# Weight roundings and a norm's bias in PSUM, with new steps for the layers behind attention, in a two-block transformer kernel

### What does this kernel compute?

```python
x = _layernorm(x + _L0_attn_ref(x, Wq, Wk, Wv, Wo, bo))   # 16 heads of 64, causal softmax
x = _layernorm(x + _L0_ffn_ref(x, W1, b1, W2, b2))
x = _layernorm(x + _L1_attn_ref(x, qkv_w, ...))           # rounded weights and activations
x = _layernorm(x + _L1_ffn_ref(x, Wg, bg, W1, b1, W2, b2))  # 16 experts, one per token, 128 slots each

def _quantize(W):                       # in _L0_ffn_ref, for W1 and W2
    gamma = jnp.mean(jnp.abs(W))
    return jnp.clip(jnp.round(W / (gamma + EPS)), -1.0, 1.0)
h = jax.nn.relu(x @ Wq1.T + b1)
out = h @ Wq2.T + b2
```

### What does the change do?

Four things are changed.

- `quantise` no longer frees the sums' bank first. It rounds in that bank instead of in the SBUF tile `rounded`, which is gone, and frees it when the last rounding is done.
- `norm(g,1)` copies the bias `pb_b` into columns 128 to 255 of the bank of `down(g)` for groups 0 to 2, and `third(g)` reads it there. Group 3 reads it from SBUF as before.
- `total` has 16 columns instead of 4, so each group has its own.
- Step numbers in all five tables are new.

```diff
-POOL_AT = ((311, 320), (357, 452), (420, 477), (458, 567))
+POOL_AT = ((311, 356), (361, 425), (425, 479), (460, 569))
...
         def quantise():
             fill = wait_full(dve, "sums")
-            dve.tensor_scalar(t.gamma[:], bank(fill)[:, 0:2], 1.0 / (FF * D), EPS, ALU.mult, ALU.add)\
-                .then_inc(t.tail_free[fill.bank], 1)
-            wait_free(dve, "sums")
+            c.step(dve.tensor_scalar(t.gamma[:], bank(fill)[:, 0:2], 1.0 / (FF * D), EPS, ALU.mult, ALU.add))
             c.step(dve.reciprocal(t.inv_gamma[:], t.gamma[:]))
+            rounded = bank(fill)
             for k, (w, q) in enumerate(((m.ffn_w1[:].rearrange("p a n -> p (a n)"), t.w1q), (m.ffn_w2[:], t.w2q))):
-                c.step(dve.tensor_scalar(t.rounded[:], w, t.inv_gamma[:, k:k + 1], ROUND, ALU.mult, ALU.add))
-                c.step(dve.tensor_scalar(t.rounded[:], t.rounded[:], -ROUND, 1.0, ALU.add, ALU.min))
-                last = dve.tensor_scalar(q[:], t.rounded[:], -1.0, None, ALU.max)
+                c.step(dve.tensor_scalar(rounded, w, t.inv_gamma[:, k:k + 1], ROUND, ALU.mult, ALU.add))
+                c.step(dve.tensor_scalar(rounded, rounded, -ROUND, 1.0, ALU.add, ALU.min))
+                last = dve.tensor_scalar(q[:], rounded, -1.0, None, ALU.max)
                 if k == 0:
                     c.step(last)
             last.then_inc(t.quantised, 1)
+            dve.wait_ge(t.quantised, 1)
+            dve.sem_inc(t.tail_free[fill.bank], 1)
...
             c.step(dve.tensor_tensor(t.r[g][:], bank(fill).rearrange("p (a n) -> p a n", n=D), x, ALU.add))
+            if n == 1 and g < GROUPS - 1:
+                dve.wait_ge(t.early, 16 * 3)
+                c.mark(dve.tensor_copy(bank(fill)[:, D:2 * D], t.pb_b[:]))
             statistics(dve, c, t, t.r[g], n, g, bank(fill), None if n else t.off_ready)
...
             x = t.x3[g][:, :, 0:D]
-            dve.wait_ge(t.early, 16 * 3)
+            fill = FILLS["down", g, 0]
+            if g < GROUPS - 1:
+                bias = bank(fill)[:, D:2 * D]
+            else:
+                dve.wait_ge(t.early, 16 * 3)
+                bias = t.pb_b[:]
             for k in range(4):
                 last = dve.scalar_tensor_tensor(x[:, k, :], t.r[g][:, k, :], t.rstd[:, 1, 4 * g + k:4 * g + k + 1],
-                                                t.pb_b[:], ALU.mult, ALU.add)
+                                                bias, ALU.mult, ALU.add)
```

More of the change, by code:

```diff
@@ L255 @@
 POOL_STAGES = (("second", 0), ("scatter", 0))
-PE_AT = ((292, 292, 292, 298, 300, 303, 304, 305, 305, 305, 305, 306, 318, 319, 322, 367, 382), (296, 299, 300, 308, 311, 311, 312, 313, 313, 314, 314, 314, 323, 342, 357, 352, 383), (315, 315, 317, 320, 322, 324, 326, 327, 327, 327, 328, 333, 341, 347, 374, 385, 397), (339, 340, 340, 344, 358, 358, 364, 365, 367, 368, 378, 381, 418, 429, 450, 405, 432))
-ACT_AT = ((296, 301, 303, 304, 305, 306, 318, 325, 391, 328), (306, 310, 312, 313, 313, 314, 325, 333, 386, 347), (325, 327, 328, 328, 329, 331, 331, 332, 396, 374), (336, 343, 351, 354, 362, 390, 410, 415, 436, 442))
-DVE_AT = ((291, 295, 296, 296, 301, 303, 306, 315, 320, 387, 321), (295, 306, 306, 306, 308, 314, 314, 342, 361, 410, 353), (314, 316, 320, 322, 328, 328, 334, 346, 378, 430, 377), (339, 342, 354, 376, 376, 377, 382, 431, 448, 444, 444))
-POOL_AT = ((311, 320), (357, 452), (420, 477), (458, 567))
-ONCE_AT = (288, 289, 292, 290, 295, 296, 315, 323, 335, 334, 356, 351, 277, 454)
+PE_AT = ((292, 292, 292, 298, 300, 303, 304, 305, 305, 305, 305, 306, 318, 319, 322, 371, 385), (296, 299, 300, 309, 311, 311, 312, 313, 313, 314, 314, 314, 324, 351, 361, 356, 386), (315, 315, 316, 320, 322, 323, 326, 327, 326, 327, 328, 333, 341, 344, 368, 385, 394), (339, 340, 340, 342, 358, 362, 364, 367, 367, 376, 378, 381, 403, 431, 447, 402, 434))
+ACT_AT = ((296, 301, 303, 304, 305, 306, 318, 325, 391, 328), (306, 310, 312, 313, 313, 314, 325, 339, 390, 351), (325, 327, 328, 328, 329, 331, 331, 332, 396, 374), (336, 343, 351, 354, 361, 389, 397, 414, 437, 444))
+DVE_AT = ((291, 295, 296, 296, 301, 303, 306, 315, 321, 387, 325), (295, 306, 306, 306, 308, 314, 314, 343, 353, 417, 358), (314, 318, 322, 324, 330, 330, 336, 348, 384, 427, 376), (339, 342, 365, 376, 376, 377, 378, 427, 449, 440, 440))
+POOL_AT = ((311, 356), (361, 425), (425, 479), (460, 569))
+ONCE_AT = (288, 289, 292, 289, 295, 296, 315, 326, 338, 333, 356, 351, 279, 454)
 WIDE = ()
@@ L426, in __init__ @@
         self.slotu = keep("slotu", [P, TILES], U32)
-        self.total = keep("total", [P, 4])
+        self.total = keep("total", [P, TILES])
         self.eps = keep("eps", [P, 1])
@@ L443, in __init__ @@
         self.x1t = [at(f"x1t{i}", w + 4096 + 2048 * i, [P, 2, G], F16) for i in range(2)]
-        self.rounded = at("rounded", w + 8192, [P, FF])
         self.spread = at("spread", w + 8192, [1, 4, P])
@@ L615, in share @@
 def share(dve, c, t, g):
-    c.step(dve.tensor_reduce(t.total[:], t.ex[:, 4 * g:4 * g + 4, :], AX, ALU.add))
-    dve.reciprocal(t.x3[g][:, :, D + 1], t.total[:]).then_inc(t.shared, 1)
+    s = slice(4 * g, 4 * g + 4)
+    c.step(dve.tensor_reduce(t.total[:, s], t.ex[:, s, :], AX, ALU.add))
+    dve.reciprocal(t.x3[g][:, :, D + 1], t.total[:, s]).then_inc(t.shared, 1)
 def scatter(pool, t, k):
@@ L1358, in third @@
             dve.wait_ge(t.mean_ready, g + 1)
-            fill = FILLS["down", g, 0]
             statistics(dve, c, t, x, 2, g, bank(fill), t.off_ready)
```

### What does the profiler show before the change?

How to read it: one execution, slowest core, us unless ns; L and a number is a source line. 1 busy time by engine, 2 the same in 40 slices (tenths; PEclk the granted TensorE clock), 3 DMA queues, 4 the chain that set the end, 5 groups by cost and what they waited for, 6 DMA issues and landing times.

```text
span 850.3 us, 26452 instructions
## 1 busy us (share of the span) xinstructions
PE 771.2 (91%) x10839; PEld 508.2 (60%) x10839; DVE 620.6 (73%) x1446; ACT 672.8 (79%) x902; POOL 641.6 (75%) x402
## 2 busy tenths in 40 slices
PE   5789989999999999999999999999999997866386
PEld 2345556566656665666666666666667765664286
DVE  5788768787777777677777767776678385787586
ACT  4366888999999999999999999999998895422164
POOL 5356778898989889988989898988989776244324
PEclk9799999999999999999999999999999998777588
DMA  6232142223123211412051214123351100170262
GB/s 183 59 52 44 28 99 65 61 67 64 30 55 85 45 38 39 107 27 51 21 107 27 52 44 94 17 51 72 69 119 21 21 15 1 39 237 13 62 205 79
DMA packets 86915, 54.55 MB, mean 64 GB/s; under 512 B 39796, under 2 KB 83192, under 8 KB 86662
## 3 DMA queue, kind: packets, MB, share of 16 engines
q1 hardware_dynamic: 85046, 49.79, 25.6%
q10 hardware_dynamic: 720, 1.57, 0.6%
q0 software_dynamic: 1024, 1.45, 0.5%
HBM read 15.47 MB, written 4.23 MB: 23 GB/s over the span
## 4 chain that ended last, share of the span: by engine, by line
PE 66%; DVE 18%; ACT 9%; issue 5%; DMA 1%; DVEq 0%; POOLq 0%; ACTq 0%
PE psum L792 12%; PE psum L795 11%; PE psum L748 8%; PE psum L818 8%; PE psum L822 6%; PE psum L820 6%; ACT prob L1065 5%; DVE part_max L1211 5%; PE psum L756 1%; ACT kq L1037 1%; DVE kq L1193 1%; PE psum L794 1%; PE psum L716 1%; PE psum L717 1%; PE psum L718 1%
## 5 line engine op out<-in xcount | busy, mean ns | idle before, releaser
L1527 POOL TENSOR_TENSOR prob_lo<-prob,prob_hi 128x1024 f16<-128x1024 f32 (+1 forms) x320 | 582.5, 1846 | 123.9 <-ACT prob_hi L1070 95.3
L1211 DVE TENSOR_REDUCE part_max<-psum 128x2 f32<-128x1024 f32 (+1 forms) x320 | 332.2, 1060 | 85.4 <-PE psum L748 52.4
L1065 ACT ACTIVATE prob<-psum 128x1024 f32<-128x1024 f32 (+1 forms) x320 | 284.1, 888 | 62.0 <-PE psum L795 59.7
L1070 ACT ACTIVATE prob_hi<-prob 128x1024 f16<-128x1024 f32 (+1 forms) x320 | 297.2, 929 | 10.2
L818 PE MATMUL psum<-values,prob_hi 128*128 128x65 f16 x2176 | 233.6, 194 | 1.2 <-POOL prob_lo L1527 1.1
L792 PE MATMUL psum<-high 128*128 128x512 f16 (+3 forms) x640 | 224.5, 351 | 8.0 <-DMA mixed<-shift 1.5
L820 PE MATMUL psum<-values,prob_hi 128*128 128x64 f16 x2176 | 231.7, 192 | 0.0
L822 PE MATMUL psum<-values,prob_lo 128*128 128x65 f16 x2176 | 231.6, 195 | 0.0
L818 PEld LDWEIGHTS psum<-values,prob_hi 128*128 128x128 f16 x2176 | 199.5, 98 | 42.9 <-issue 20.4
L795 PE MATMUL psum<-mixed 65*128 65x512 f16 (+3 forms) x640 | 221.2, 350 | 0.0
L820 PEld LDWEIGHTS psum<-values,prob_hi 128*128 128x128 f16 x2176 | 201.0, 97 | 11.8 <-issue 0.3
(11 more groups left out here) (223 smaller groups left out, 931.5 us busy)
## 6 DMA issues: line engine op xcount, KB each, us to landing
high<-kq SPq DMA_DIRECT2D x128, 128.0 KB
mixed<-kq SPq DMA_DIRECT2D x64, 128.0 KB
ew<-in_L_ffn_W SPq DMA_DIRECT2D x32, 256.0 KB, 5.0
expert_rows<-zero SPq DMA_DIRECT2D x1, 1040.0 KB, 7.0
xe<-expert_rows SPq DMA_DIRECT2D x4, 260.0 KB, 5.1
prob<-in_L_attn_x SPq DMA_DIRECT2D x4, 256.0 KB, 4.3
mixed<-shift SPq DMA_DIRECT2D x64, 1.0 KB
eb<-in_L_ffn_b SPq DMA_DIRECT2D x1, 1024.0 KB, 4.8
```

The lines of the kernel that those rows point to most:

```text
L1065: act.activation(m.prob[i % PROB_RING][:, 0:u.width], src, ACT.Exp, scale=EXP_SCALE)\
L1070: act.activation(m.prob_hi[i % HI_RING][:, 0:u.width], m.prob[i % PROB_RING][:, 0:u.width], ACT.Copy)\
L1211: last = dve.tensor_reduce(m.part_max[:, g % 2, :, r, c:c + 1], src[:, :, col:col + width], AX, ALU.max)
L1527: pool.tensor_tensor(m.prob_lo[i % LOW_RING][:, c], m.prob[i % PROB_RING][:, c], m.prob_hi[i % HI_RING][:, c], ALU.subtract).then_inc(low, 1)
```

### How fast was the old version?

| | us |
|---|---|
| three runs | 847.82, 848.14, 851.04 |
| median | 848.14 |
| profiled execution | 852.44 |
| its span, first to last instruction | 850.3 |
| TensorE, VectorE, ScalarE, GpSimd busy | 771.2, 620.6, 672.8, 641.6 |
| mean granted TensorE clock | 0.951 |

### What did the forecast say?

TensorE was taken to bound the kernel, with stretches where other engines decide. Terms -5.1 - 2.4 - 0.9 + 0.3 + 0.25 + 1.3 = -6.6 us took the 848.14 median to 841.5, range 839.0 to 845.5.

### Faster or slower?

Change in run time: -1.2%.

| kernel | runs | median us | least to most |
|---|---|---|---|
| before, all its runs in the experiments | 68 | 849.9 | 845.1 to 855.8 |
| changed, first comparison | 4 | 839.5 | 838.0 to 842.2 |
| changed, second comparison (`after_again`) | 6 | 840.9 | 839.0 to 844.5 |

The ratio to the kernel before was 0.9877, with a 95% interval of 0.9849 to 0.9905, and in the second comparison 0.9909 (0.9880 to 0.9937). All ten runs of the changed kernel have a median of 840.3 us. So the change takes 9.6 us off by these medians, some 1.1% (by the two ratios 10.4 and 7.7 us); the forecast was 6.6 off and 841.5.

The account below looks back on a forecast made before the run.

Parts of the forecast that it names:

- Part 1: Group 0's third norm: bias in PSUM removes 5.38 us of wait, one copy adds 0.25; net -5.1 us.
- Part 2: TensorE behind the hole, 706.62 to 712.0 us: full clock instead of half, -2.4 us (0 to -2.7).
- Rival A: TensorE's clock stays low from 701.5 us despite the shorter wait: -4.2 us, 843.9; chance 0.1.
- Rival C: The third norm's four still wait with bias in PSUM, so nothing is removed: 849.3 us; chance 0.04.
- Parts 3 and 4: TensorE: `project(2,2)` one step earlier, -0.9 us; `up(2,1)` and `up(2,2)` re-sorted, +0.3 at most; group 2's copy +0.25.
- Part 5: TensorE: `gate(1)` moved between `turn(3,0)` and `up(3,0)`, where nothing is idle; `count(1)` gives back 0.5; net +1.3 us.
- Part 6: GpSimd: `scatter(1)` moves ahead of `second(2)`; queue free in time by 0.9 us, so 0; from above 2.0.
- B: Group 3's third norm, bias still in SBUF, waits for `second(2)` on GpSimd: up to +2.0, 843.5 us; chance 0.12.
- D: Late slots(1) delay GpSimd's queue and make the kernel slower: at 776.2, +4.4 us, 852.5; chance 0.04.
- Part 7: VectorE: the weights' six roundings through PSUM take 4.1 us instead of 6.0, worth nothing on the path.

Follow-up runs that it names:

- one_input: Kernel before with group 0's four third-norm instructions reading one SBUF tensor, bias left out; the four took 6.31 us for 6.52; ran once, 849.4 us.
- split_low: Kernel before with each GpSimd `prob_lo` of nine units around group 0's third norm written as eight pieces; ratio 1.0002 (0.9976 to 1.0028).
- round_only: Kernel before with only the roundings of the two feed-forward weights going through PSUM; ratio 1.0017 (0.9990 to 1.0045).

### Why the prediction came out as it did

The time lay in its range, and the direction and the main step were right. Of the 9.6 us, 3.0 are more than forecast. That the time is off by 1.2 only is luck: the base of 848.14, a median of three runs, lay 1.8 below that of the 68.

**Part 1** (wait -5.1, copy 0.25): -5.22 in A, copy 0.295. Right, to 0.1 us. Its reason was half right: `one_input` shows that one SBUF tensor is enough to wait. What it concluded, that a PSUM operand ends the wait, held for all that met a `prob_lo`: group 0's four and the first of group 1's. The rest of the 12 had none beside them.

**Part 2** (clock -2.4): -2.57 in the pair and 1.4 to 2.6 by the run. Rival A is out: the hole of 0.37 us is followed by 1.00. That the clock stays because the hole is short is not the whole reason, as `split_low` shows. Rival C is out with part 1.

**Parts 3 and 4** (-0.9 and +0.3, group 2's copy +0.25): `r` of norm(2,0) came 0.76 earlier and the copy cost 0.18. But at the good clock C is 25.48 with the new steps and 25.16 with the old, so by norm(2,1) the 0.76 is given back and 0.3 more. As parts of the sum they nearly cancel: +0.5 in place of -0.35.

**Part 5** (+1.3): +1.31 in the pair, 0.9 by the means over fourteen profiles. `gate(1)`, before a wait's filler, now stands with `gate(2)` in one row of TensorE:

```profile
750.00 3.44 PE L928 MATMUL psum<-wg,x3t 128*128 128x16 f32 x16
```

**Part 6 and rivals B and D** (0): the queue on GpSimd ran as replayed, scatter(1) from 761.41, `second(2)` from 766.35 (by the start of this profile 763.5 and 768.4; forecast 765.3 and 770.2), `second(3)` without waiting for it. `third(3)` did run beside `second(2)`, and its four took 1.18 us in place of 1.14:

```profile
766.35 3.29 POOL L1542 TENSOR_SCALAR x<-r,mv,rstd 128x128 f32<-128x128 f32 x4
...
769.80 3.12 POOL L1542 TENSOR_SCALAR x<-r,mv,rstd 128x128 f32<-128x128 f32 x4 [0.16 <-DVE x L1361]
```

So the overlap cost next to nothing; `second(2)` itself is 0.16 longer. The rule by which B had each of the four wait for a whole instruction of 0.78 us is not borne out for this pair, and the measurement decides. B is out, D too.

**Part 7** (0): right, by `round_only`. One reading in it was off: `r` at 659.44 did not wait for TensorE, whose last rows ended at 659.06, but for the last rounding at 659.52. That is why it came 0.34 us earlier, and since ScalarE's scaling did not, the part is still worth nothing.

**What was missing.** First, the sentence that from group 3's choice on "the order is the old one on all engines, so what is won there reaches the end" was true of the order and wrong of the time: three instructions more on VectorE took away a pause of 2.7 us at the branch. That stretch, forecast as 60.6 us in both, was 57.35 in the changed kernel's profile, from the choice at 778.55 to 835.9:

```profile
778.55 0.21 DVE L571 TENSOR_TENSOR logit<-psum,bg_b 128x64 f32<-128x64 f32 x1
```

By the fourteen profiles it is 2.1 us, so -6.6 becomes -8.7; the last 0.9 of the 9.6 is not assigned, and a short C that comes more often could be it. The pause stood in the rows of before as 2.66 us of "issue", and I had counted it as fixed. Second, the 4.3 us by which the profiled run lay above the median had been left without a cause. It has one in part: its clock of 0.951 is the lowest of the levels, and C at 28.22 shows where. The 2.74 us of C and the 2.05 of the start are why the two profiles differ by 14.4 us and the times by 9.6. They also explain two signs that came out larger than forecast: less the start, attention's last weighing was 10 us earlier (8 to 9) and group 3's choice 9.1 (6 to 7), most of the difference being C.

### What carries over to other kernels?

An instruction on VectorE that works in SBUF alone can take several times its length beside GpSimd; a small operand copied to PSUM ahead of time costs 0.2 to 0.3 us and ends the wait, where cutting GpSimd's work into pieces only hands it on. Before giving a gain to its cause, undo each part by itself and add one kernel that has the same count of instructions and none of the effect: here a good fifth of the gain came with the padding. And where runs fall into levels of granted clock, one profile against one profile shows differences of 2 to 3 us that belong to neither kernel.

### What did the runs show of the hardware?

- With 1446 instructions on VectorE the branch began with two pauses, 3.8 to 4.0 and then 1.6 to 2.7 us; with 1449 to 1458 only the first was there. Three instructions far ahead of it are worth 0.3%.
- One hole of 2.54 us on TensorE left the granted clock at 1.00, and holes of 5.5 and 6.9 us were followed by 0.50 and 0.61 for the next 5 us. But holes of 0.81 and 1.92 us, with work between them, were followed by 0.50 as well. The level behind the later, shorter holes (730 to 746 in the kernel before) varied between kernels that are the same up to there, and with it C by 2 to 3 us.
- Four `tensor_scalar` of 128 columns with one SBUF tensor took 0.95 to 2.17 us each beside GpSimd's `tensor_tensor` of 2.1, and a copy of 128 columns into PSUM took 0.295 us there and with GpSimd idle.
- Beside GpSimd's `tensor_scalar` (0.78 us each) four `scalar_tensor_tensor` with two SBUF tensors took 1.18 us for 1.14, and GpSimd's four 3.29 for 3.13.
- `TENSOR_REDUCE` of 512 columns from SBUF ran at 0.72 us, start to start, beside GpSimd's `second` and parts of two `prob_lo` (6.45 for nine); such a sum in the kernel before has a length of 0.63, so there was next to no waiting.
